# Refined attention: the multiplication by the reciprocal row sums on GpSimd

## The edit

VectorE still forms the reciprocals of the row sums, at the step where it did, and no longer waits for them or multiplies. GpSimd waits for the reciprocals and multiplies each row, in the same two parts and steps, behind its addition of the step. TensorE's count of finished rows now follows the order in which GpSimd finishes them.

```diff
+    normed = []
+    for m in range(END):
+        for last, (k, lo, hi) in ends.items():
+            middle = (lo + hi + 1) // 2
+            for part in range(2):
+                if last + held[last] + behind[k] + part == m:
+                    normed += [(k, g) for g in (range(lo, middle) if part == 0 else range(middle, hi))]
...
             def transpose(t):
                 _, k, g, c0 = turns[t]
-                pe.wait_ge(p_normed, NG * k + g + 1)
+                pe.wait_ge(p_normed, normed.index((k, g)) + 1)
...
         def _(pool):
...
+            def normalize(k, g):
+                nc.gpsimd.tensor_scalar(row(k, g), row(k, g), esum[:, k % 2, g:g + 1], None, op0=ALU.mult).then_inc(p_normed, 1)
+
             for m in range(END):
                 if at_step(m, "H") is not None:
                     add_kerple(at_step(m, "H"))
+                for last, (k, lo, hi) in ends.items():
+                    for part in range(2):
+                        if last + held[last] + behind[k] + part == m:
+                            pool.wait_ge(inverted, NG * k + hi)
+                            middle = (lo + hi + 1) // 2
+                            for g in range(lo, middle) if part == 0 else range(middle, hi):
+                                normalize(k, g)
...
         def _(dve):
...
             def invert(k, lo, hi):
                 dve.wait_ge(p_made, NG * k + hi)
                 nc.vector.reciprocal(esum[:, k % 2, lo:hi], esum[:, k % 2, lo:hi]).then_inc(inverted, hi - lo)
-                dve.wait_ge(inverted, NG * k + hi)
-
-            def normalize(k, g):
-                nc.vector.tensor_scalar(row(k, g), row(k, g), esum[:, k % 2, g:g + 1], None, op0=ALU.mult).then_inc(p_normed, 1)
...
-                for part in range(2):
-                    for last, (k, lo, hi) in ends.items():
-                        if last + held[last] + behind[k] + part == m:
-                            middle = (lo + hi + 1) // 2
-                            if part == 0:
-                                invert(k, lo, hi)
-                            for g in range(lo, middle) if part == 0 else range(middle, hi):
-                                normalize(k, g)
+                for last, (k, lo, hi) in ends.items():
+                    if last + held[last] + behind[k] == m:
+                        invert(k, lo, hi)
```

## The computation

```python
q = _apply_rope(q, cos, sin); k = _apply_rope(k, cos, sin)
scores = jnp.einsum('bhid,bhjd->bhij', q, k) * scale
kerple = -p * jnp.log1p(a * dist[None])
combined = jnp.concatenate([attn_t, kerple_t], axis=-1)
hdn = jax.nn.gelu(jnp.dot(combined, w1) + b1, approximate=False)
refined = jnp.transpose(jnp.dot(hdn, w2) + b2, (0, 3, 1, 2))
scores = scores + kerple[None] + refined
scores = jnp.where(causal[None, None], scores, -jnp.inf)
weights = jax.nn.softmax(scores, axis=-1)
out = jnp.einsum('bhij,bhjd->bhid', weights, v)
...
return jnp.dot(out, w_o)
```

## Where the time went without the edit

| | |
|---|---|
| time, median of 3 | 2591.52 us (2587.0 to 2593.44) |
| the profiled execution | 2588.12 us, span 2586.3 us |
| TensorE (PE) busy | 2219.5 us, 86% |
| VectorE (DVE) busy | 1679.4 us, 65% |
| ScalarE (ACT) busy | 1281.8 us, 50% |
| GpSimd (POOL) busy | 546.2 us, 21% |
| mean granted TensorE clock | 0.938 of full speed |

### Its profile

How to read it: one execution, slowest core, us unless ns; L and a number is a source line. 1 busy time by engine, 2 the same in 40 slices (tenths; PEclk the granted TensorE clock), 3 DMA queues, 4 the chain that set the end, 5 groups by cost and what they waited for, 6 DMA issues and landing times. The chain is left out here.

```text
span 2586.3 us, 38217 instructions
## 1 busy us (share of the span) xinstructions
PE 2219.5 (86%) x13813; PEld 1010.3 (39%) x13813; DVE 1679.4 (65%) x3212; ACT 1281.8 (50%) x2024; POOL 546.2 (21%) x727
## 2 busy tenths in 40 slices
PE   6999989999957586988878878978888888887998
PEld 3433334333256442434333423523333434335443
DVE  6777667777741365785756567457857565674677
ACT  4655436554423143675655637337656546373221
POOL 0000000000023453342313223433324132241000
PEclk9999999999968798999998999989999898997999
DMA  3000000000054225212213040152123130401443
GB/s 105 19 1 1 1 1 0 1 1 1 1 141 139 58 80 130 59 46 72 69 51 82 11 114 32 36 131 62 54 60 81 44 87 8 106 17 64 102 98 82
DMA packets 127019, 145.07 MB, mean 56 GB/s; under 512 B 20160, under 2 KB 97632, under 8 KB 124384
## 3 DMA queue, kind: packets, MB, share of 16 engines
q1 hardware_dynamic: 124800, 138.59, 20.3%
q0 software_dynamic: 2048, 4.20, 0.5%
HBM read 50.85 MB, written 20.59 MB: 28 GB/s over the span
## 5 line engine op out<-in xcount | busy, mean ns | idle before, releaser
L1642 ACT ACTIVATE work<-work 128x1024 f32<-128x1024 f32 (+24 forms) x304 | 280.6, 932 | 442.0 <-DVE work L1716 441.3
L1716 DVE TENSOR_TENSOR work<-ps,hid_tab 128x512 f32<-128x512 f32 (+30 forms) x768 | 353.7, 511 | 189.2 <-PE ps L1573 187.8
L1687 POOL TENSOR_TENSOR arena<-arena,score_tab 128x512 f32<-128x512 f32 (+27 forms) x384 | 360.9, 942 | 504.2 <-PE ps L1573 504.2
L1573 PE MATMUL ps<-arena,kron 64*128 64x512 f32 (+24 forms) x1216 | 325.3, 615 | 93.0 <-DMA arena<-xT 82.5
L637 ACT ACTIVATE ca_p<-ca_s,exp_shift 128x1024 f32<-128x1024 f32 x256 | 271.2, 1110 | 249.7 <-PE ca_s L580 249.7
L1583 PE MATMUL ps<-work,kron 128*64 128x512 f32 (+24 forms) x1216 | 303.8, 577 | 69.1 <-ACT work L1642 36.9
L649 DVE TENSOR_TENSOR ca_acc<-ca_acc,ca_p 128x1024 f32<-128x1024 f32 x192 | 233.1, 1214 | 72.0 <-ACT ca_p L637 65.0
L580 PE MATMUL ca_s<-qT,kT 64*128 64x512 f32 x1024 | 257.0, 621 | 4.0 <-PEq L67 3.6
L591 PE MATMUL ca_o<-ca_p,V 128*64 128x512 f32 x1024 | 247.5, 605 | 0.0
L1598 PE MATMUL ps<-ident,arena 128*128 128x128 f32 x1152 | 207.4, 304 | 21.1 <-ACT arena L1654 9.6
L1598 PEld LDWEIGHTS ps<-ident,arena 128*128 128x128 f32 x1152 | 131.1, 149 | 228.9 <-issue 180.8
(11 more groups left out here) (274 smaller groups left out, 2802.3 us busy)
## 6 DMA issues: line engine op xcount, KB each, us to landing
arena<-stage SPq DMA_DIRECT2D x80, 256.0 KB, 3.7
arena<-xT SPq DMA_DIRECT2D x80, 256.0 KB, 3.7
wb<-expert_weights SPq DMA_DIRECT2D x32, 512.0 KB, 6.3
queries<-arena SPq DMA_DIRECT2D x16, 512.0 KB, 3.5
qs<-queries SPq DMA_DIRECT2D x14, 512.0 KB, 4.3
arena<-stage SPq DMA_DIRECT2D x16, 224.0 KB, 3.3
arena<-xT SPq DMA_DIRECT2D x16, 224.0 KB, 3.4
second_weights<-second SPq DMA_DIRECT2D x1, 3472.0 KB, 15.4
```

What stands on the lines that cost most here:

```text
L1573: last = nc.tensor.matmul(hp(m, a)[:, 0:groups * w].rearrange("p (g w) -> p g w", g=groups), kron1[half, :], F(n)[half, :, :], start=True, ...
L1642: nc.scalar.activation(h2, h2, ACT.Gelu).then_inc(gelu_made, 1)
L1687: last = nc.gpsimd.tensor_tensor(f, f, score_tab[:, start:start + w], op=ALU.add)
L1716: last = nc.vector.tensor_tensor(hs(n)[:, a * BANK + i * w:a * BANK + i * w + w], hp(m, a)[:, i * w:i * w + w], hid_tab[:, start:start + w ...
```

## On the chip

The kernel now needs 1.3% more time.

| | before | after |
|---|---|---|
| time, median of 4 | 2589.79 us (2587.0 to 2593.44) | 2625.99 us (2623.98 to 2631.36) |
| the profiled execution's span | 2586.3 us | 2629.6 us |
| TensorE busy | 2219.5 us | 2253.7 us |
| VectorE busy | 1679.4 us | 1568.8 us |
| GpSimd busy | 546.2 us | 932.4 us |

The ratio after to before is 1.0134, with a 95% interval of 1.0118 to 1.015: 36 us slower, where 13 us less were forecast and the range ended at 2596. The busy times, spans and clocks are those of one profiled execution each.

The account below looks back on a forecast made before the run. The prediction took TensorE as binding, with VectorE mostly hidden under it. 25 us of waits and 3 us from gelu inputs come back, less 15 us for later first rows: 13 us net, 2578 us, range 2558 to 2596.

Parts of the forecast that it names:

- VectorE's relief: In the steps where VectorE makes TensorE late: moving the multiplications off VectorE gives back 25 us of waits and 3 us more.
- TensorE's waits on three lines of VectorE: Row-maximum addition 31.0 us, hidden sum 10.0, normalizing 8.3, together 49.3 us; half, 25 us, was expected back.
- gelu inputs that come earlier: At the gelu inputs: their coming earlier was expected to bring 3 us more.
- The 8.3 us of waits on the multiplication: TensorE's waits on VectorE's normalizing itself, counted whole in the 49.3 us of which half would come back.
- Later rows are needed a step or more apart and should be ready in time: In a row group, after its first row: later rows on GpSimd should be ready in time; no wait was counted.
- 15 us for later first rows: At the first transposes of some 50 row groups: a later first row costs 0.3 us each, 15 us.
- The price of a row: GpSimd's multiplication of a 544-column row: at most 1.35 us, against 0.95 on VectorE, estimated from its 512-column addition of 1.27.
- That GpSimd had room: On GpSimd, which takes over the multiplications: it was busy only 21% of the span.
- The strongest way to the other side: GpSimd at 2.5 us a row, each group's first transposes 1 us later: 22 us more, 2614 us; slower by over 0.3%: 0.16.

## Looking back

### Why the prediction was wrong

**The cause.** The change made the kernel 36 us slower (2589.79 to 2625.99 us) because of the places where a tile's last rows are all that is left to do (drains). There the multiplication is on TensorE's path, and GpSimd needs 2.7 to 2.8 us for a row of about 1000 columns. At the end of each batch eight such rows took GpSimd 22.04 us, and TensorE's stretch from the last refining product to the end of the output projection grew from 32.3 to 48.3 us (second batch; the first alike). With only those 16 of the 256 rows on GpSimd and all others on VectorE, the kernel took 2627.65 us, ratio 1.0141: all of the loss. With those 16 on VectorE and all others on GpSimd it took 2595.62 us, ratio 1.0004 (0.9986 to 1.0023). By the times and traces of the runs told here, VectorE's relief gave back 28 us, and GpSimd's rows cost about 32 us at the ends of the batches, 19 at a second drain in each batch and 13 elsewhere: 36 us more.

**VectorE's relief, forecast at 28 us: right as a sum, in part by luck.** It was put together from half of TensorE's waits on three lines of VectorE (49.3 us in all, 25 of them) and 3 us from gelu inputs that come earlier. With the 240 other rows multiplied by nobody, and the 16 on VectorE as before, the kernel took 2563.85 us, ratio 0.9878 (0.9854 to 0.9903): 28 us less. In its trace those three waits were 30.3 us, so 19 came back and not 25, and TensorE's waits on gelu fell by 0.6 us (36.9 to 36.3) and not by 3. Waits on VectorE's copies of the scores, which the sum did not have, fell from 7.9 to 3.4 us, and TensorE was busy 3.3 us less in the attention stage (1162.6 to 1159.3 us). The 8.3 us of waits on the multiplication should not have been counted whole: 6.9 of them lie at the ends of the batches, where the move made them longer.

**"Later rows are needed a step or more apart and should be ready in time": the step that failed.** It was read at one row group in the middle of a tile. There it is true: GpSimd's two rows took 3.27 us, the transposes waited 0.39 us, and in the trace nothing waited for its additions behind. Where a tile has few or no units behind it, a step lasts little longer than its transposes, and the rows are needed one after another: at the batch's end TensorE took them up 2.7 to 2.8 us apart, each time behind a stop of 0.7 to 0.9 us for GpSimd, where before it ran all 64 transposes in 10.0 us. The tile of 896 keys, followed by a tile of one block of 128 keys, is the second such place: with its rows on GpSimd (and the batches' ends on VectorE) 44.7 us passed from its last refining product to its projection, and 35.1 where nobody multiplies. These 9.7 us, and 9.3 in the second batch, make 19 of the 32 us that GpSimd cost outside the batches' ends.

**"15 us for later first rows", 50 groups at 0.3 us: near in size, and not where the loss was.** With GpSimd left out of the batches' ends and, for the last eight rows, of the tile of 896 keys, the kernel took 2578.75 us, ratio 0.9927 (0.9905 to 0.995). TensorE's waits on GpSimd then are 9.3 us, at 10 of the 50 groups, and the distance to the kernel without the multiplications is 13 us (0.9927 less 0.9878, of 2592 us), about the 15 us forecast. That all of it comes from first rows is not shown. A step more of room for the transposes of every group, with only the batches' ends on VectorE, took the waits outside the tile of 896 keys from 9.3 to 3.3 us and left the time at 2595.6 us; without the multiplications the same later step cost 6 us (2563.85 to 2569.47).

**The price of a row: 1.35 us as a bound from above for 544 columns was too low.** It measured 1.65 us, and 2.85 for 1024. The step was that a multiplication by a column can't cost more than an addition with a table, since it reads one operand less; 512 columns took 1575 ns against 1279. The row widths were the larger omission: the 544 columns of the group looked at stood for rows of up to 1024. That GpSimd had room was true, but no answer to this: in the attention stage it was busy 31% before and 57% after, and what counted was how soon a row was ready.

**The strongest way to the other side** had GpSimd slow and every group waiting 1 us longer, 2614 us. The row was slow (1.65 us at 544 columns, 2.5 at about 890), but mid-tile most groups hid it: the trace after shows ten stops there, the longest 1.8 us. The loss sat in two places of each batch, and was larger.

**What the stops do beside the waiting.** At the end of the second batch the granted clock was 0.50, the lower level of 1.2 GHz, while TensorE was fed row by row (0.78 over the transposes before), and the value products behind took 16.90 us instead of 14.19. This is in the 48.3 us above.

The Trainium skill, "GPSIMD Engine Reference", section 4.1, calls elementwise work on GpSimd about twice as slow as on VectorE for two inputs and "roughly line-rate" for one. The traces disagree for this operation, which reads one tile and a column of factors: 512 columns took 1575 ns against VectorE's 482, and more than the 1279 of GpSimd's addition of two tiles.

### What to carry to other kernels

Work that is hidden in the steady steps of a pipeline is bare in its drains, the stretches where the last rows run with nothing beside them. So cost a move to a slower engine first there, and at the width of those rows, not at a group in the middle. A slower engine can still be the better one for the rest: here GpSimd for 224 rows and VectorE for the 32 rows of the two drains gave 0.9927 of the time before, where all rows on GpSimd gave 1.0134.

### What the runs showed of the hardware

- A multiplication by a per-partition column on GpSimd took 1575 ns for 512 columns and 2846 for 1024, 2.48 ns a column, where VectorE took 482 and 748.
- VectorE's own price moved with what GpSimd did. In the kernel before, two rows of 544 columns took 1.89 us under GpSimd's addition, whereas the wider rows of 1024 took 748 ns each elsewhere. In the other direction, the negation of four maxima on VectorE took 231 ns in the mean before, and 332 after, with GpSimd busy for 57% of the stage instead of 31%. The Trainium skill, "SBUF — State Buffer", section "SBUF: two separate sides", tells of a port pair that the two engines share and lock for a whole instruction; the two readings agree with that, and no run here isolates it.
